# ScalarE's order in the unit loop: the SiLU of the next x directly behind the first gate

**Profiler page.** How to read it: one execution, slowest core, us unless ns; L and a number is a source line. 1 busy time by engine, 2 the same in 40 slices (tenths; PEclk the granted TensorE clock), 3 DMA queues, 4 the chain that set the end, 5 groups by cost and what they waited for, 6 DMA issues and landing times.

```text
span 483.4 us, 10449 instructions; the slowest of 8 cores (468.2 to 483.4 us)
## 1 busy us (share of the span) xinstructions
PE 401.4 (83%) x3570; PEld 313.5 (65%) x3570; DVE 336.1 (70%) x720; ACT 253.9 (53%) x429; POOL 173.9 (36%) x171
## 2 busy tenths in 40 slices
PE   0932966149889989889898969989989999999997
PEld 0310345027658777667676747878868888888886
DVE  3899965786899999999998794444566666653010
ACT  1520582835576789797796936521266565551000
POOL 0899842400843646675955644510000000000000
PEclk9985995657979999899898989999999999999999
DMA  7997996300164838575746830450003233210000
GB/s 189 308 271 199 290 327 230 100 1 1 35 195 110 218 112 195 110 236 119 211 75 121 279 62 13 114 191 0 1 1 123 96 132 132 89 45 12 23 29 28
DMA packets 20916, 60.72 MB, mean 126 GB/s; under 512 B 3744, under 2 KB 9728, under 8 KB 18176
## 3 DMA queue, kind: packets, MB, share of 16 engines
q1 hardware_dynamic: 20864, 60.04, 43.8%
HBM read 50.48 MB, written 9.56 MB: 124 GB/s over the span
## 4 chain that ended last, share of the span: by engine, by line
PE 45%; DVE 13%; issue 8%; DMA 7%; ACT 5%; SPq 1%; POOL 1%; DVEq 0%; ACTq 0%; POOLq 0%
PE m_pi L741 15%; PE m_nb L741 11%; PE m_pg L741 10%; DVE m_dec L1254 3%; PE m_py L741 3%; DMA m_dec<-scratch_decay 2%; DMA m_rs<-scratch_rs 2%; PE m_pt L741 2%; DMA scratch_rs<-m_sd 2%; DVE m_dec L1260 2%; PE m_py L825 1%; DVE m_dec L1263 1%; DVE m_acc L1237 1%; SPq L696 1%; DVE m_acc L1230 1%
## 5 line engine op out<-in xcount | busy, mean ns | idle before, releaser
L741 PE MATMUL m_pi<-m_xsp,w_hi 128*128 128x257 f16 x576 | 106.2, 288 | 3.1 <-ACT m_zs L1032 3.1
L741 PE MATMUL m_pi<-m_xsp,w_lo 128*128 128x257 f16 x288 | 82.7, 287 | 0.0
L741 PEld LDWEIGHTS m_pi<-m_xsp,w_hi 128*128 128x128 f16 x576 | 55.6, 102 | 19.6 <-issue 8.8
L245 PE MATMUL s_rot<-s_wd_in,s_had 128*128 128x512 f32 x64 | 35.1, 684 | 28.3 <-DMA s_wd_in<-scratch_turned 15.9
L463 POOL TENSOR_TENSOR w_lo<-w_st,w_hi 128x1024 f16<-128x1024 f32 x18 | 38.3, 2133 | 32.7 <-ACT w_st L458 32.7
L741 PE MATMUL m_nb<-m_xsp,w_hi 128*128 128x257 f16 x256 | 44.1, 273 | 1.2 <-ACT m_xs L1206 1.1
L245 PEld LDWEIGHTS s_rot<-s_wd_in,s_had 128*128 128x128 f32 x64 | 11.8, 213 | 50.7 <-issue 50.4
L741 PE MATMUL m_pg<-m_xsp,w_hi 128*128 128x257 f16 x256 | 44.1, 273 | 0.0
L1254 DVE TENSOR_TENSOR_SCAN m_dec<-m_dec,m_nb 128x257 f32<-128x257 f32 x64 | 38.4, 662 | 3.9 <-DMA m_dec<-scratch_decay 3.9
L1535 DVE SCALAR_TENSOR_TENSOR m_xs<-m_pg,m_acc,m_xs 128x257 f32<-128x257 f32 x32 | 15.5, 484 | 32.8 <-PE m_pg L741 29.7
L1237 DVE SCALAR_TENSOR_TENSOR m_acc<-m_pi,m_cwm,m_acc 128x254 f32<-128x254 f32 (+2 forms) x90 | 36.4, 471 | 0.0
(11 more groups left out here) (337 smaller groups left out, 1058.1 us busy)
## 6 DMA issues: line engine op xcount, KB each, us to landing
m_dec<-scratch_decay SPq DMA_DIRECT2D x16, 772.0 KB, 6.8
w_st<-in_W_in SPq DMA_DIRECT2D x9, 1024.0 KB, 10.2
w_st<-in_W_ug SPq DMA_DIRECT2D x16, 512.0 KB, 6.0
s_wd_in<-in_W_down SPq DMA_DIRECT2D x4, 1024.0 KB, 11.1
scratch_turned<-s_wd_out SPq DMA_DIRECT2D x16, 256.0 KB, 7.5
s_wd_in<-scratch_turned SPq DMA_DIRECT2D x4, 1024.0 KB, 11.7
scratch_w_down<-s_wd_out SPq DMA_DIRECT2D x4, 1024.0 KB, 13.5
m_o_st<-in_W_out SPq DMA_DIRECT2D x8, 512.0 KB, 5.9
```

The lines of the kernel that those rows point to most:

```text
L245: nc.tensor.matmul(rot[n % 2][:, :], matrix[:, :], wd_in[:, n, :], start=True, stop=True).then_inc(rotated, 1)
L741: ins = nc.tensor.matmul(dst, lhs, rhs, start=start and k == first and m == 0, stop=end and k == stop - 1 and m == 2)
```

**Starting point.**

- time, median of 2 runs: 482.53 us (480.08 to 484.98)
- time of the profiled execution: 484.97 us
- its span, slowest core (4): 483.4 us
- spans of the 8 cores: 468.2 to 483.4 us
- busy on that core: PE, DVE, ACT, POOL: 401.4, 336.1, 253.9, 173.9 us
- unit loop on that core: from about 134 to 300 us

**Task.**

```python
zxbcdt = (hidden_states @ W_in + b_in) * mup_vector
z, xBC, dt = ...                       # 2048, 2048 + 2*8*32 and 32 columns
conv = causal depthwise convolution of xBC with 4 taps
xBC = silu(conv + conv_b)              # x, B, C
a = exp(softplus(dt + dt_bias) * -exp(A_log))
states = scan of a and dt * x * B along the 257 tokens
y = einsum('blhps,blhs->blhp', states, C) + D_param * x
y = y * silu(z)
y = y * rsqrt(mean(y * y in each of 8 groups) + EPS) * norm_w
h = h + y @ W_out + b_out
```

**Modification.** In ScalarE's program for a unit, the SiLU of the next unit's x and the square of the unit before now stand directly behind the first gate tile, and the weight split, the split of the FFN weights and the high halves come after them. SiLU and square have also changed places. Unit 0 keeps its order. No other engine's program is touched.

```diff
                 if u + 1 < UNITS:
                     gate_tile(u + 1, 0)
-                if Unit.chunk(u) < CHUNKS_IN:
+                if u == 0:
                     keep["split_hi"](act, Unit.chunk(u), u % 2)
-                if u == 0:
                     silu_cb(1, 0)
                     silu_cb(1, 1)
+                if u + 1 < UNITS:
+                    silu_x(u + 1)
+                if u:
+                    square(u - 1)
+                if u and Unit.chunk(u) < CHUNKS_IN:
+                    keep["split_hi"](act, Unit.chunk(u), u % 2)
                 if u > UNITS - LEAD:
                     split_ug(u - UNITS + LEAD - 1)
                 if u % 2 and u >= 5:
                     high(u - 5)
                     high(u - 4)
-                if u:
-                    square(u - 1)
                 if u + 1 < UNITS:
-                    silu_x(u + 1)
                     gate_tile(u + 1, 1)
```

**Estimate beforehand.** The prediction took VectorE to bound the unit loop. Some five pairs with a weight split, about 0.5 us each, gave +2.5 us, lighter units about -0.5 us: 482.5 + 2 = 484.5 us, range 480.0 to 489.0.

**Effect.** The kernel now needs 0.7% more time.

The changed kernel took 485.03 us (median of 27 runs) against 482.9 us (26 runs) before. The ratio is 1.007, with a 95% interval from 1.0042 to 1.0098: slower by 0.7%, or 3.4 us, clear of the noise. The ratio compares fast runs with fast runs, so it is not the quotient of the two medians.

The account below looks back on a forecast made before the run.

Parts of the forecast that it names:

- What bounds the loop: Unit loop: VectorE, the recurrence engine, sets the pace, at 8 to 9 tenths in the slices; ScalarE holds 5 to 9.
- TensorE's wait for the SiLU is mostly off the path: Before the transposes: of the SiLU's lateness only what VectorE feels counts; VectorE waited 2.7 us for those transposes.
- VectorE's two rows of waits: VectorE in the loop: 2.7 us waiting for the transposes and 3.1 us for ScalarE's evacuation of x, 5.8 us together.
- the delayed split makes the evacuation late: Even unit: split starts at the convolution's end, so the second x tile's evacuation starts at 210.27, not 209.17, 1.1 us late.
- the ring: Experiments' theory, ScalarE and VectorE: split behind the convolution's end lengthens the serial way to the next convolution; evacuation wait 10.1 us.
- the earlier SiLU takes back up to 0.6 us a pair: Odd unit: transposes about 2.3 us earlier, next x tile sooner, up to 0.6 us off VectorE's wait in the following even unit.
- a further 0.5 us in the units without a split: Lighter units that split no weights: a little time comes back, about -0.5 us in all.
- The sum: Whole kernel: +2.5 us from some five pairs and about -0.5 us from lighter units, 482.5 + 2 = 484.5 us.
- The two terms: Loop: late evacuation costs 1.1 us a pair; earlier SiLU gains up to 0.6 us a pair, lighter units 0.5 us.
- The way to the other side: Loop: ScalarE's idle time absorbs the delay, earlier transposes remove most of VectorE's 5.8 us of waits, about 478 us.

**Why the prediction was right in sign and size, and where its steps were not.**

**The main cause.** The kernel became 0.7% slower (ratio 1.007, 1.0042 to 1.0098) because ScalarE's weight split, 2.1 us in two passes, moved from beside VectorE's convolution to behind its end. ScalarE now idles until the convolution ends (29.9 us in the loop, 4.6 us before) and then owes the split before the evacuation and the gate that the next convolution and projection need. VectorE's wait for the evacuation went from 3.1 to 10.1 us. With only the split put back ahead of the SiLU, the kernel took 0.9883 of before (0.982 to 0.9945, 4 runs). So the split's new place costs 1.9%, and the other half of the change, SiLU and square ahead of the high halves, gains 1.2%. With the split in its new place but its second pass nearly emptied (low halves left unscaled), the loop from the convolution of unit 1 to that of unit 14 got 8.0 us shorter (132.8 to 124.8 us); with the split ahead of the SiLU the same cut made it no shorter (121.8 and 122.5 us).

**What bounds the loop: right. That TensorE's wait for the SiLU is mostly off the path: wrong.** The prediction said both. VectorE does set the pace: in the kernel with the split put back, VectorE's wait for the evacuation of x was down from 3.1 to 0.2 us and that for the transposes from 2.7 to 1.9 us. VectorE was busy for 31.69 of 32 us between 230 and 262 us, and the loop from unit 1 to 14 went from 129.6 to 121.8 us. But this gain of 7.8 us came with the late SiLU, for which TensorE had waited 7.3 us in before, gone. It is more than the 5.8 us that the prediction read from VectorE's two rows of waits: VectorE's whole idle time from unit 1 to 14 was 9.1 us, and it fell to 3.0 us. The prediction's reading of the slices was a little off too: from the 12th slice to the 22nd VectorE stands at 8 or 9 tenths, but at 7, 9 and 4 in the last three of the loop, and ScalarE ranges from 6 to 9, with one 3.

**That the delayed split makes the evacuation late: right in kind, too small.** The prediction set it at 1.1 us a pair of units, about 5 us in five pairs. Measured, it is 11.0 us over the loop from unit 1 to 14 (132.8 us against 121.8 us with the split put back), about 2 us a pair. Two things were missing. The 1.1 us was counted from the evacuation of before, which was itself late and kept VectorE waiting; with the split put back, an even unit's SiLU was followed by the evacuation after 5.24 us, in the changed kernel after 7.01 us. And only the even unit's path through the evacuation was counted. The loss is mostly there (putting only the even units' splits back brought 8.0 of the 11.0 us of loop, and a ratio of 0.9963), but the ring has a second exit: the first gate tile holds up TensorE, whose wait for it went from 1.0 to 9.5 us. When the split of W_out, 1.5 us a unit, was moved from ahead of the evacuation to behind it, VectorE's wait there fell to 1.5 us, and 5.1 us of waiting for the transposes took its place. The kernel stayed at 1.0056.

**That the earlier SiLU takes back up to 0.6 us a pair, and a further 0.5 us in the units without a split: the term that missed most.** Its real worth is 7.8 us over the loop (129.6 to 121.8). All but 0.4 us of it comes behind unit 6, where the high halves used to stand ahead of the SiLU: 61.6 to 56.0 us in units 6 to 12, and 20.9 to 19.0 us in units 12 to 14. The prediction put the earlier transposes, and the x tile that follows them, at no more than the 0.6 us that VectorE waited in one unit. The trace of before shows what stands behind such a wait: TensorE, idle for 1.59 us before the transposes, was late with the next projections, and ScalarE waited another 2.37 us for the x tile. Where the matmuls also ran slowly (24 of them in 4.30 us instead of 2.77 us), that came on top. In the unit where the cores can be compared its share is the smaller one: from unit 6 to unit 7, 11.7 to 11.9 us on the five cores of before with slow matmuls there, 10.7 us on the three without, and 9.3 to 10.3 us with the split put back. On the slowest core the granted clock was 0.96 and 0.89 in the stretches from 190 to 230 and 230 to 262 us in before, and 1.00 in both with the split put back.

**The sum: right by cancellation.** The two terms were each too small by a factor of two or more. The difference of the measured ones (-7.8 + 11.0 = +3.2 us) lies near the forecast +2 us by luck. The forecast also spread the loss evenly over five pairs. In fact 3.7 us of it fell before unit 6, where the kernel before had nothing to gain from an early SiLU (47.5 us, and 47.1 us with the split put back), and a part came back at the end (20.9 to 19.5 us).

**The way to the other side** was about 478 us by the early SiLU removing VectorE's waits. It was real, but only the other half of the change: with the split kept ahead, 476.93 us was measured beside 482.05 us of before.

**What stays open.** The shares of the clock and of the mere shift of the transposes in the gain of the early SiLU were read from the cores of the traces, not tested: no run separated them, nor square from high halves. Not all of the loop's gain reaches the end: from unit 14 to the end the kernel took 206.5 us before, 207.1 us changed, 208.7 us with the split put back and 210.4 us with only the even units' splits put back (medians over the cores). With the split put back that is -7.8 + 2.2 = -5.6 us, which is the measured 1.2%; why the end gets longer was not looked into. And TensorE's wait for the first gate was never taken away alone. The kernel meant for it moved the second gate tile ahead of the split instead, and took 1.0106 of before with TensorE's wait for the first at 10.3 us.

**What to carry to other kernels.**

Before moving an operation ahead of others on an in-order engine, look at what it waits for. If it waits for a slower engine, all work passed over loses its place beside that engine and is added to the serial way back. Move it ahead of what it doesn't need to wait longer for, and leave as much work in front of it as fills the wait. And when a change moves two things, price each by the ring from one use of the slow engine to the next, along every exit that leads back to it, and not from the waits that one trace happens to show.

**What the runs showed of the hardware.**

The same matmuls ran at two speeds: 24 of them took 2.77 us or 4.30 us, the latter mostly at the slow level, and the mean granted clock over 32 us was 1.00 or 0.89. An idle stretch before them went with it but did not decide it. In before, TensorE stood idle for 1.44 to 1.59 us ahead of the transposes 32 times on the eight cores; 20 times slow matmuls followed, 12 times not. After 2.11 us of idle time at 212.12 us in the changed kernel, they ran at full speed. The Trainium skill's page "TensorE: Matmul & The Clock Gate", under "Part 1: The HAM clock gate", gives the clock gate a half-rate and a full-rate state. The rows of before agree: three of these matmuls took 0.33 us from start to start or 0.64 to 0.65 us, about twice as long, and means between the levels are then a mix of the two in time.

A switch of ScalarE's table cost 1.3 us here: in the kernel before, the pass of W_out that ended at 186.80 us was followed by the load and then by the next activation at 188.11 us. The Trainium skill's page "ScalarE: Activation LUTs", under "What ACT_TABLE_LOAD costs", gives 1283 ns for the load, with which the trace agrees, and a drain that brings the switch to 2.66 us, which the trace doesn't show. By the measurement the two switches of an odd unit are 2.6 us of the ring, the rows being these of before:

```profile
186.08 0.72 ACT L1069 ACTIVATE m_o_st<-m_o_st,nw 128x512 f32<-128x512 f32 x1
186.82 1.28 ACT L1159 ACT_TABLE_LOAD   x1
188.11 0.20 ACT L1159 ACTIVATE m_warm<-m_eps_g 128x1 f32<-128x1 f32 x1
```

VectorE's subtraction of 6 columns, 0.16 us alone, took 1.06 us when GpSimd was in the middle of a multiplication. In before, VectorE's and GpSimd's rows end at 210.88 and 210.85 us:

```profile
209.82 1.06 DVE L1230 TENSOR_TENSOR m_acc<-m_acc,m_early 128x6 f32<-128x6 f32 x1 [0.24 <-ACT m_acc L1042]
```
```profile
209.58 1.27 POOL L1582 TENSOR_TENSOR m_yg<-m_yg,m_zs 128x514 f32<-128x514 f32 x1
```

The six multiply-adds with one input in PSUM took 2.42 to 2.43 us whether GpSimd ran (from 189.81 us in before) or not (from 200.63 us). The Trainium skill's "GPSIMD Engine Reference", under "Specifications", says that GpSimd shares its way into SBUF with VectorE's instructions that have two SBUF inputs, and the trace agrees.
